# A graph attention layer with x and adj handed over in two layouts, and without transposes on TensorE

## The diff under test

The host hands over x and adj a second time, in a transposed layout; the kernel loads both layouts. There are no transposes on TensorE. The eight PSUM banks go to Wh (four, two for each of two blocks) and hp (four), and the groups of the second multiplication run in another order. exp(min(z, 0)) - 1, made with a relu pass, becomes min(exp(z), 1), with the 1 left out before the layer norm. In the first batch two blocks are multiplied together.

```diff
+    laid_out = {
+        "x": x.reshape(B * T, P, D),
+        "xT": x.reshape(B, T, P, K, P).transpose(0, 1, 4, 3, 2).reshape(B * T, P, K * P),
+        "adj": adj.reshape(B * T, P, N),
+        "adjT": adj.reshape(B, N, T, P).transpose(0, 2, 3, 1).reshape(B * T, P, N),
...
-        xT_ps = [psum(f"xT_ps{c}", [P, KB, P]) for c in range(2)]
-        adjT_ps = [psum(f"adjT_ps{c}", [P, T, P]) for c in range(2)]
-        Wh_ps = [psum(f"Wh_ps{h}", [P, BANK]) for h in range(2)]
-        hp_ps = [psum(f"hp_ps{h}", [P, BANK]) for h in range(2)]
+        Wh_ps = [[psum(f"Wh_ps{t}{h}", [P, BANK]) for h in range(HALVES)] for t in range(2)]
+        hp_ps = [psum(f"hp_ps{g}", [P, BANK]) for g in range(4)]
...
+        HP_ORDER = [(0, 0), (1, 0), (0, 1), (1, 1), (2, 0), (3, 0), (2, 1), (3, 1)]
...
         # TensorE
-                    if t < T - 1:
-                        transpose_x(n + 1, visit, q, t + 1, False)
-                    elif not last:
-                        transpose_x(n + 1, visit + q, 1 - q, 0, False)
-                    transpose_adj(n, t, not first or t >= 2)
+                    pe.wait_ge(xT_low_ready, n + 1)
                     for h in range(HALVES):
-                        pe.wait_ge(Wh_a_ready, 2 * n + h - 1)
+                        pe.wait_ge(Wh_a_ready, 2 * (n - 2) + h + 1)
                         for k in range(K):
                             if t == T - 1 and h == 1 and k == 2:
-                                pe.wait_ge(wide_ready, b + 1)
-                                nc.tensor.matmul(adjT_ps[0][0:1, 0, 0:1], wide_rows[:], ones[:],
-                                                 start=True, stop=True).then_inc(wide_summed, 1)
+                                if not first:
+                                    pe.wait_ge(z_ready, 8 * b)
+                                count_wide(b)      # waits for wide_ready, writes hp_ps[0]
...
         # ACT, a block
                     if not first:
+                        act.wait_ge(z_ready, 8 * (b - 1) + HP_AFTER[t])
+                        if t > 1:
+                            act.wait_ge(sq_ready, n - T - 1)
                         exp_z(n - T, t)            # now from z, without a relu before it
-                    if t < T - 1 or not last:
-                        split_x(n + 1, t + 1)
-                    act.wait_ge(adjT_done, n + 1)
-                    nc.scalar.activation(adjT[:, :, t * P:(t + 1) * P], adjT_ps[t % 2][:],
-                                         ACT.Copy).then_inc(adjT_ready, 1)
+                    if not (first and t == 0) and (t < T - 1 or not last):
+                        act.wait_ge(Wh_done, 2 * n)
+                        split_xT(n + 1, (t + 1) % 2, 2 * b + (t + 1) // 2 + 1)
+                    act.wait_ge(adjT_float, n + 1)
+                    if not first:
+                        act.wait_ge(hp_done, 8 * b)
+                    nc.scalar.activation(adjT_high[:, t, :], adjT_raw[:, t, :], ACT.Copy).then_inc(adjT_high_ready, 1)
...
         # DVE, a block
                     if not first:
-                        add_x(n - T, 1 - q, t)
...
-                        split_x(n + 1, t + 1)
-                    if t < T - 1:
-                        adj_to_float(b, t + 1)
-                    elif not last:
-                        adj_to_float(b + 1, 0)
-                    count_neighbours(n, t, False)
-                    split_adj(n, t)
+                        add_x(b - 1, n - T, t)     # min(exp(z), 1) + x
+                        residual_sum(n - T, t)
+                    adjT_to_float(b, t)
+                    count_neighbours(b, n, t, first and t == 0)
+                    split_adjT(n, t)
                     if t == T - 1:
                         dve.wait_ge(adj_sq_ready, n + 1)
                         nc.vector.tensor_scalar(wide_row[:], adj_sq_sum[:], WIDE * WIDE, None, ALU.is_gt, ALU.add,
                                                 accum_out=wide_rows[:]).then_inc(wide_ready, 1)
-                    split_Wh(n, t, 0, False)
+                    split_Wh(n, t, 0, first and t == 0)
                     if t == T - 1:
                         exponents(b, 0, first)
-                    if not first:
-                        residual_sum(n - T, t)
-                    if t == T - 1:
                         scales(b, 0, first)
```

More of the change, by code:

```diff
@@ L35 @@
 F32R = mybir.dt.float32r
+BF16 = mybir.dt.bfloat16
 I32 = mybir.dt.int32
@@ L42, with gat_layer @@
 BIG = 3.0e38
[L45 to L50, removed]
+def gat_layer(nc, x, xT, adj, adjT, W, a, out):
+    B = 32
+    T, K, D, N, H, F = 4, 8, 1024, 512, 16, 64
     HALVES = D // BANK
     HB = BANK // F
[L53 to L60, removed]
     with ExitStack() as ctx:
@@ L79, in gat_layer @@
         Wh_low = sb("Wh_low", [P, T, D], F32R)
-        adj_tile = sb("adj_tile", [P, T, N])
-        adjT = sb("adjT", [P, T, N], F32R)
+        adjT_raw = sb("adjT_raw", [P, T, N])
+        adjT_high = sb("adjT_high", [P, T, N], F32R)
         adjT_low = sb("adjT_low", [P, T, N], F32R)
-        adj_sq = sb("adj_sq", [P, N], mybir.dt.bfloat16)
+        adj_row = sb("adj_row", [P, T, N])
+        x_row = sb("x_row", [P, T, D])
+        z = sb("z", [P, T, D])
+        e_buf = sb("e_buf", [P, 2, D])
+        Wh_a = sb("Wh_a", [P, D])
+        a_sum = sb("a_sum", [P, D])
+        adj_sq = sb("adj_sq", [P, N], BF16)
+        nonzero = sb("nonzero", [P, N], BF16)
         adj_sq_sum = sb("adj_sq_sum", [P, T])
@@ L174, in gat_layer, with over_batches @@
         SOFTMAX_STEPS = 9
[L176 to L183, removed]
+        HP_ORDER = [(0, 0), (1, 0), (0, 1), (1, 1), (2, 0), (3, 0), (2, 1), (3, 1)]
+        HP_AFTER = [3, 4, 7, 8]
+        def over_batches(batch):
+            batch(0, True, False)
+            with ctx_engine[0].Fori(0, B // 2 - 1) as turn:
+                batch(2 * turn + 1, False, False)
+                batch(2 * turn + 2, False, False)
+            batch(B - 1, False, True)
+        ctx_engine = [None]
         block = ctx.enter_context(nc.Block())
@@ L195, in store, with load_adjT @@
+            def load_adjT(n, t):
+                sp.dma_start(adjT_raw[:, t, :].bitcast(I32), adjT[n, :, :]).then_inc(adjT_loaded[t], 16)
             def store(n, t):
                 sp.wait_ge(norm_ready, n + 1)
[L197 to L201, removed]
+                sp.dma_start(out[n, :, :], z[:, t, :]).then_inc(out_stored[t], 16)
@@ L202, in _ @@
+            load_xT(0, 0)
+            sp.dma_start(W_place[0], W[0, :, :]).then_inc(W_loaded[0], 16)
+            load_xT(1, 1)
+            for k in range(1, T):
+                sp.dma_start(W_place[k], W[k, :, :]).then_inc(W_loaded[k], 16)
             for k in range(T, K):
                 sp.wait_ge(W_low_ready, k - T + 1)
[L204 to L208, removed]
@@ L209, in _ @@
-            for t in range(1, T):
+                sp.dma_start(W_place[k - T], W[k, :, :]).then_inc(W_loaded[k - T], 16)
+            sp.dma_start(e_buf[:].rearrange("p q d -> p (q d)"), a.to_broadcast([P, 2 * D])).then_inc(a_loaded, 16)
+            for t in range(T):
                 load_adj(t, t)
-                if t > 1:
-                    load_x(t, 0, t)
-            def batch(b, visit, q, first, last):
+                load_adjT(t, t)
+            for t in range(T):
+                load_x(t, t)
@@ L215, in batch @@
+            def batch(b, first, last):
                 for t in range(T):
                     n = T * b + t
+                    if t < T - 2 or not last:
+                        sp.wait_ge(xT_low_ready, n + 1)
+                        load_xT(n + 2, t % 2)
+                    if not first:
+                        sp.wait_ge(residual_ready, n - T + 1)
+                        load_x(n, t)
+                        if t > 0:
+                            store(n - T - 1, t - 1)
                     if not last:
-                        if not first:
-                            sp.wait_ge(residual_ready, n - T + 1)
@@ L224, in batch @@
                         load_adj(n + T, t)
-                    if not first and t > 0:
-                        store(n - T - 1, t - 1)
+                        sp.wait_ge(adjT_low_ready, n + 1)
+                        load_adjT(n + T, t)
                 if not first:
                     store(T * b - 1, T - 1)
-            over_batches(sp, batch)
+            over_batches(batch)
             for t in range(T):
@@ L237, in _ @@
         def _(pe):
[L238 to L256, removed]
+            ctx_engine[0] = pe
             def product(t, k, h):
@@ L286, in first_product @@
-            def first_product():
-                for k in range(K):
-                    if k == K - 1:
-                        transpose_x(1, 0, 0, 1, False)
-                        transpose_adj(0, 0, False)
-                    if k % KB == 0:
-                        pe.wait_ge(xT_low_ready, k // KB + 1)
-                    pe.wait_ge(W_low_ready, k + 1)
```

(180 more changed lines are left out.)

189 lines of the change are left out of this document (74 added, 115 removed).

## The program it belongs to

```python
# x: (32, 512, 1024) f32, adj: (32, 512, 512) int32 with values 0 and 1
def gnn(h, adj, adj_weight, W, a):        # W (1, 1024, 1024), a (1, 16, 128, 1)
    H, F = (16, 64)
    Wh = jnp.matmul(h, W).reshape(B, N, H, F).transpose(0, 2, 1, 3)
    Wh1 = jnp.matmul(Wh, a[:, :, :F, :])
    Wh2 = jnp.matmul(Wh, a[:, :, F:, :])
    e = leaky_relu(Wh1 + Wh2, negative_slope=0.2)
    att = softmax(where((adj == 0)[:, None], -9e15, e), axis=-1)
    att = att * adj_weight[:, None]
    h_prime = jnp.matmul(att, Wh).transpose(0, 2, 1, 3).reshape(B, N, H * F)
    return elu(h_prime)

def reference(x, adj, W, a):
    return layernorm(x + gnn(x, adj, adj, W, a), axis=-1)
```

## Where the time went without the edit

| | before |
|---|---|
| time, median of three runs | 2094.19 us (2093.53 to 2095.44) |
| span of the profiled execution | 2091.8 us |
| PE busy | 2051.2 us (98%) |
| PE weight loads busy | 1702.1 us (81%) |
| DVE busy | 1455.6 us (70%) |
| ACT busy | 1013.6 us (48%) |
| mean granted TensorE clock | 0.996 |
| transposes of x, busy | 134.3 us |
| transposes of adj, busy | 76.9 us |
| DMA | 84 GB/s |

### Profiler output for the unedited kernel

How to read it: one execution, slowest core, us unless ns; L and a number is a source line. 1 busy time by engine, 2 the same in 40 slices (tenths; PEclk the granted TensorE clock), 3 DMA queues, 4 the chain that set the end, 5 groups by cost and what they waited for, 6 DMA issues and landing times.

```text
span 2091.8 us, 30496 instructions
## 1 busy us (share of the span) xinstructions
PE 2051.2 (98%) x9792; PEld 1702.1 (81%) x9792; DVE 1455.6 (70%) x2953; ACT 1013.6 (48%) x1641; POOL 246.7 (12%) x1036
## 2 busy tenths in 40 slices
PE   8999999999999999999999999999999999999996
PEld 6888888888888888888888888888888888888885
DVE  5677766777667677666776767767677676776676
ACT  3345554445544455444554445554445444455446
POOL 0011111111111111110111111111111111111112
PEclk9999999999999999999999999999999999999998
DMA  5122222222222222222222222222222222222211
GB/s 216 47 76 87 91 76 77 77 98 90 81 73 82 84 86 91 76 76 77 86 91 76 76 77 87 97 70 80 73 100 86 87 80 73 81 86 91 76 46 71
DMA packets 56741, 175.41 MB, mean 84 GB/s; under 512 B 6288, under 2 KB 6288, under 8 KB 56464
## 3 DMA queue, kind: packets, MB, share of 16 engines
q1 hardware_dynamic: 56592, 173.04, 24.1%
HBM read 105.91 MB, written 67.11 MB: 83 GB/s over the span
## 4 chain that ended last, share of the span: by engine, by line
PE 97%; issue 1%; DMA 1%; ACT 0%; POOL 0%; SPq 0%; DVE 0%; POOLq 0%; DVEq 0%
PE Wh_ps L262 23%; PE Wh_ps L264 22%; PE Wh_ps L263 22%; PE hp_ps L282 11%; PE hp_ps L280 11%; PE xT_ps L246 5%; PE adjT_ps L254 3%; DMA x_tile<-in_x 0%; DMA z<-in_W 0%; PE adjT_ps L325 0%; POOL rstd L662 0%; POOL var_eps L660 0%; ACT z L359 0%; SPq L193 0%; SPq L201 0%
## 5 line engine op out<-in xcount | busy, mean ns | idle before, releaser
L262 PE MATMUL Wh_ps<-W_high,xT_high 128*128 128x512 f32 x2048 | 816.4, 399 | 2.1 <-DVE xT_low L443 2.1
L264 PE MATMUL Wh_ps<-W_high,xT_low 128*128 128x512 f32 x2048 | 801.2, 391 | 0.0
L263 PE MATMUL Wh_ps<-W_low,xT_high 128*128 128x512 f32 x2048 | 798.5, 390 | 0.0
L466 DVE TENSOR_TENSOR Wh_low<-Wh_ps,Wh_high 128x512 fp32r<-128x512 f32 x256 | 176.9, 691 | 432.3 <-ACT Wh_high L398 432.3
L264 PEld LDWEIGHTS Wh_ps<-W_high,xT_low 128*128 128x128 f32 x2048 | 385.3, 188 | 84.0
L262 PEld LDWEIGHTS Wh_ps<-W_high,xT_high 128*128 128x128 f32 x2048 | 385.6, 188 | 78.1 <-DVE xT_low L443 2.5
L263 PEld LDWEIGHTS Wh_ps<-W_low,xT_high 128*128 128x128 f32 x2048 | 386.2, 189 | 76.6
L280 PE MATMUL hp_ps<-Wh_high,adjT 128*128 128x512 f32 x1024 | 398.5, 389 | 0.0
L282 PE MATMUL hp_ps<-Wh_low,adjT 128*128 128x512 f32 x1024 | 398.4, 389 | 0.0
L398 ACT ACTIVATE Wh_high<-Wh_ps 128x512 fp32r<-128x512 f32 x256 | 152.9, 598 | 404.1 <-PE Wh_ps L264 404.1
L527 DVE TENSOR_TENSOR z<-hp_ps,att_scale 128x512 f32<-128x512 f32 x256 | 176.9, 691 | 151.1 <-PE hp_ps L282 146.8
(11 more groups left out here) (70 smaller groups left out, 1632.8 us busy)
## 6 DMA issues: line engine op xcount, KB each, us to landing
x_tile<-in_x SPq DMA_DIRECT2D x128, 512.0 KB, 3.3
out<-z SPq DMA_DIRECT2D x128, 512.0 KB, 3.6
adj_tile<-in_adj SPq DMA_DIRECT2D x128, 256.0 KB, 2.9
z<-in_W SPq DMA_DIRECT2D x8, 512.0 KB, 5.3
elu_neg<-in_a SPq DMA_DIRECT2D x1, 1024.0 KB, 8.9
```

The source lines that it names most:

```text
L262: nc.tensor.matmul(Wh_ps[h][:], high, W_high[:, k, cols], start=(k == 0), stop=False)
L263: nc.tensor.matmul(Wh_ps[h][:], high, W_low[:, k, cols], start=False, stop=False)
L264: return nc.tensor.matmul(Wh_ps[h][:], low, W_high[:, k, cols], start=False, stop=(k == K - 1))
L466: nc.vector.tensor_tensor(Wh_low[:, t, cols], Wh_ps[h][:], Wh_high[:, t, cols].bitcast(F32), ALU.subtract).then_inc(Wh_low_ready, 1)
```

## On the chip

The edit saved 4.3% of the run time.

With the change the kernel takes 2003.78 us (median; 2002.47 to 2007.83) against 2093.90 us before on the same chip: a ratio of 0.9572, 95% interval 0.9558 to 0.9585, so 90 us less.

What follows compares the result with a forecast made beforehand. The prediction took TensorE, busy 98% of the span, as the bound: 2094 - 172 (transposes) + 93 (wait) + 3 (tail) + 25 (clock) = 2043, set to 2035 us as the lag guess was high; range 1980 to 2085.

Steps and rivals of the forecast that it cites:

- its transposes: TensorE, ahead of each block: removing them saves about 1.35 us for each of 128 blocks, 172 us in all.
- The wait: TensorE's wide-row matmul in the fourth block waits for DVE's wide_row: about 2.9 us in each of 32 batches, 93 us.
- Its rows: Profile timings: Wh_low 0.8 us after the block's start, wide_row 6.3 us after Wh_low, residual sum in front 1.3 us.
- its guess for the lag: ACT works late and passes lag between blocks; wide_row ready 9.5 to 10 us after block start, guessed on the high side.
- The clock: TensorE's products may run slower after a wait: half of 1.6 us a batch counted, 25 us.
- The tail: End of the kernel: the last batch's residual work is no longer interleaved, costing some 3 us.
- the dropped relu pass: On ACT, 1.05 us a block removed; no gain counted, as ACT isn't on the path.

## Looking back

### Why the prediction was right, and where its size was off

The kernel was forecast to get faster, at 2035 us within 1980 to 2085; it takes 2003.8 us, 90 us less than before. The mechanism held; the forecast was 31 us too high and the sum behind it, 2043 us, 39 us.

The main cause of the gain: TensorE was busy for 98% of the span, and its transposes are gone. Twelve of them stood ahead of each block and made it last 12.24 us instead of 10.88 us. That is 1.36 us for each of 124 blocks between the first and the last count, about 168 us, as the last batch had eight transposes fewer; forecast was 172 us for all 128 blocks. With the count of wide rows left out of the changed kernel, it took 1955.3 us; with twelve transposes put back ahead of each of its blocks, 2069.6 us, and blocks again started 12.24 us apart. More than half of this, 95 us, is given back, and that was forecast too (at 118 us): TensorE now waits in each batch for DVE's flags of wide rows.

Point by point, over the 31 repeated batches:

- The wait. Forecast 2.9 us a batch for 32 batches, 93 us. Measured: 31 waits, 30 of them of 2.5 us, 77.4 us idle, and some 80 us with the edges of each gap counted. The flags were there 9.4 us after the block's start, where the forecast had 9.5 to 10. Its rows gave 8.4 us of that (0.8 + 6.3 + 1.3); the rest was its guess for the lag, so that it came this near is in part luck. The forecast's reason, that the residual sum and ACT's order delay the flags and that the lag is passed on from block to block, was right in its second half. In the third block of a batch ACT waited 4.77 us for DVE's float adjacency, squared adj only then, and came late to Wh's high part, for which DVE in turn waits. With ACT squaring adj in its idle stretch and the flags made and counted early, nothing left out, the kernel took 1924.8 us and TensorE had no such wait. The first half doesn't hold as a remedy: the residual sum does stand ahead of the flags in DVE's order, yet with it alone put back to its old place the kernel took 2141.6 us and TensorE waited 3.8 us a batch, since ACT then stood 379 us for the mean.
- The clock. Forecast half of 1.6 us a batch, 25 us. Measured: it fell to 1.2 GHz in 11 of 31 batches, for 3.4 us each, and those batches lasted 1.3 us longer, some 15 us.
- The tail. Forecast 3 us more; the trace shows 4.9 us more behind the last count. Ahead of the first it shows 4.3 us less; the forecast had some 5 us for these four blocks within its 172 us.
- What was missing: TensorE's instructions. The kernel before moved 140 packets of instructions, 2.29 MB, and had 14 gaps of 1.0 to 1.6 us, one at each jump back of the loop, some 19 us with their edges. The changed kernel, with less code in the loop, moved 12 packets, 0.20 MB, and had one gap of some 2 us, so 17 us are saved. That the old loop's instructions had to be fetched anew in each turn and the new one's not is the reading that fits these packets. With 64 more matmuls a batch put into the side of the changed kernel's branch that never runs, the packets were back at 140 and the kernel took 2064.4 us, 61 us more for code that isn't executed. This gain was in no term of the sum, though the page of the kernel before had it in its line of instruction packets and in its waits for issue.

Together: 168 + 17 - 80 - 15 = 90 us against 89.5 us measured from count to count. Correcting the forecast's sum of 2043 by these (13 us less wait, 10 less clock, 17 of instructions, 2 more at the end) gives 2005 us. The misses nearly all lie on one side and didn't cancel.

What the wait is worth isn't its length. With the count left out altogether the kernel took 1955.3 us, 48 us less, though the wait and its clock stood for 95: behind it lay a wait for scaled rows, 37.3 us idle, that had been covered. Only where the lag itself was taken away did both go.

Left open: the forecast priced the dropped relu pass at nothing, since ACT isn't on the path. That was so before; in the changed kernel ACT is late, as shown above, and holds 14% of the chain that ended last. The relu pass that the minimum replaces was not put back alone. In the changed kernel's trace ACT finishes xT_high 0.6 us before DVE takes it up, and the pass took 1.05 us a block, so it would probably have added to the lag; that is argued and not shown. Nor was the new order of groups in PSUM tried alone, nor the three moves that brought 1924.8 us one by one.

### What to carry to other kernels

When the busiest engine is given 11% less work in a block, the others have that much less time in it too: look for the semaphore at which their order of work now comes late, walk the loop through both engines (here ACT to DVE and back), and ask whether a lag is passed on. Then put what the fast engine waits for ahead of what it doesn't, and fill an engine's wait with work that needs nothing: moving one square, the flags and the reading of their count here brought 79 us. Before adding unrolled code to a loop, even code that never runs, look at the instruction packets of the page.

### What the runs showed of the hardware

Code that isn't executed cost 61 us: the changed kernel took 2003.8 us, and 2064.4 us with 64 more matmuls a batch in the side of the branch that never runs. Per turn of two batches TensorE's loop holds, counted from the code, 1,544 matmuls and weight loads in the changed kernel (both sides of the branch), 1,736 in the one before and in the changed one with transposes back, and 1,800 with the longer branch, waits and branches not counted. The first brought 12 packets of instructions, the other three 140 each, of 16 KB. So the limit here lies between 1,544 and 1,736 of them. Transposes alone don't bring the packets back: with the transposes but without the count and the branch the loop holds 1,216, and 9 packets came. The Trainium skill (Runtime: NRT & Kernel Launch, Instruction fetch mechanics) states that TensorE holds 2048 instructions, refilled in blocks of 16 KiB, and that a taken branch to a target outside the current window of two pages forces a fetch by DMA before execution goes on. The packets' size agrees, and so do the stops of up to 3.7 us right behind the branch, with transposes put back into the changed kernel. A window of two pages doesn't agree: at the 256 instructions a block that the Trainium skill's section gives, the changed kernel's 1,544 are an estimated six blocks, and it moved 12 packets in all over 15 turns. Whether 2048 agrees isn't shown, as waits and branches aren't in the counts.

Where such a gap falls matters. In the kernel before it came at the jump back of the loop, 1.0 to 1.6 us each, and in none of the 14 places did the granted clock fall; with the transposes put back into the changed kernel the same 140 packets came with stops of 3.1 to 3.7 us behind the branch and with 55 us more of the lower clock than in the kernel with the transposes but no count.

In the changed kernel the granted clock fell in 11 of 31 batches although TensorE stood 2.5 us in all but the last of them, so an idle stretch of that length may or may not cost 1.3 us more. With the residual sum put back, 3.8 us of waiting a batch and a second stop of 1.2 us in most, the lower clock took 150 us of the span before the end instead of 41.
